# A decoder layer whose C rows start at another offset from the states they multiply

### Which function is being tuned?

```python
def step(h, ins):
    d_t, B_t, C_t, u_t = ins
    dA = jnp.exp(d_t[:, :, None] * A)
    h = h * dA + (d_t * u_t)[:, :, None] * B_t[:, None, :]
    y = jnp.einsum('bds,bs->bd', h, C_t)
    return (h, y)
```

### What was edited?

The slots of `c_rows` move by 14 words, and two further words are left free behind them, so that all buffers carved after it in this stage (`da_ring`, `h_ring`, `g` and the rest) move by 16 words. The arena grows by 12 words, from 41540 to 41552. The other carvings of the arena (memory and attention, experts) begin anew and keep their offsets. `HALF` is 512.

```diff
-        WORDS = 41540
+        WORDS = 41552
         arena = sb("arena", [P, WORDS])
...
         uT = carve(2 * JT * DI).rearrange("p (u j d) -> p u j d", u=2, j=JT)
+        carve(14)
         c_rows = by_ring(carve(4 * HALF))
+        carve(2)
         da_ring = by_ring(carve(6 * HALF))
         h_ring = by_ring(carve(8 * HALF))
```

### Where does the old version spend its time?

How to read it: one execution, slowest core, us unless ns; L and a number is a source line. 1 busy time by engine, 2 the same in 40 slices (tenths; PEclk the granted TensorE clock), 3 DMA queues, 4 the chain that set the end, 5 groups by cost and what they waited for, 6 DMA issues and landing times.

```text
span 3804.0 us, 45601 instructions
## 1 busy us (share of the span) xinstructions
PE 2862.1 (75%) x15274; PEld 2092.5 (55%) x15275; DVE 2344.1 (62%) x3190; ACT 1933.3 (51%) x3239; POOL 1890.0 (50%) x1807
## 2 busy tenths in 40 slices
PE   3787777787787987777777777777988179999930
PEld 2666556566565554565555665565565146666620
DVE  4877778778784434787777787785333123333338
ACT  4776777776673324767766867764223011111100
POOL 2777677677685010687766777776110510100042
PEclk8888999999899987889998999999998589999975
DMA  5010011011012010001100111111002111311022
GB/s 212 29 33 30 29 31 32 29 32 37 32 43 65 1 34 23 23 31 30 33 29 26 34 31 34 33 41 39 26 23 92 68 46 61 116 62 60 32 65 80
DMA packets 100973, 171.52 MB, mean 45 GB/s; under 512 B 14514, under 2 KB 52658, under 8 KB 100786
## 3 DMA queue, kind: packets, MB, share of 16 engines
q1 hardware_dynamic: 82066, 119.38, 9.9%
q0 software_dynamic: 15392, 47.99, 3.4%
q10 hardware_dynamic: 3328, 1.76, 0.2%
HBM read 126.75 MB, written 42.34 MB: 44 GB/s over the span
## 4 chain that ended last, share of the span: by engine, by line
PE 49%; DVE 21%; issue 12%; ACT 8%; POOL 8%; DMA 2%; SPq 0%; another core or an unknown queue 0%; DVEq 0%; POOLq 0%; ACTq 0%
PE psD L1056 16%; PE psD L1378 6%; PE psD L1152 6%; DVE arena L1580 6%; POOL arena L703 6%; PE psA L1172 4%; DVE arena L1528 3%; DVE arena L1561 2%; PE psD L1121 2%; PE psD L1255 2%; PE psA L1056 2%; PE psA L1230 2%; DVE arena L1565 2%; ACT arena L894 2%; ACT arena L904 1%
## 5 line engine op out<-in xcount | busy, mean ns | idle before, releaser
L703 POOL TENSOR_TENSOR arena<-arena 128x512 f32<-128x512 f32 x1024 | 1319.2, 1314 | 10.5 <-POOL carry L699 0.2
L1152 PE MATMUL psD<-ident,arena 128*128 128x128 f32 x4096 | 702.8, 298 | 450.2 <-DVE arena L1580 372.5
L1152 PEld LDWEIGHTS psD<-ident,arena 128*128 128x128 f32 x4096 | 493.4, 150 | 713.6 <-DVE arena L1580 425.4
L904 ACT ACTIVATE arena<-arena,negA 128x512 f32<-128x512 f32 x1024 | 717.0, 711 | 54.2 <-DVE arena L1580 53.8
L1580 DVE TENSOR_TENSOR_SCAN arena<-arena,carry,psD 128x512 f32<-128x512 f32 x512 | 637.5, 1269 | 150.1 <-PE psA L1172 136.4
L1580 DVE TENSOR_TENSOR_SCAN arena<-arena,psD 128x512 f32<-128x512 f32 x512 | 609.9, 1210 | 160.7 <-PE psA L1172 141.6
L1172 PE MATMUL psA<-ident,arena 128*128 128x128 f32 x4096 | 661.2, 287 | 9.5 <-POOL arena L703 9.5
L894 ACT ACTIVATE arena<-arena,bc 128x512 f32<-128x512 f32 x768 | 546.2, 712 | 174.9 <-PE psD L1152 174.6
L1172 PEld LDWEIGHTS psA<-ident,arena 128*128 128x128 f32 x4096 | 520.9, 150 | 13.1 <-POOL arena L703 13.1
L687 POOL TENSOR_SCALAR arena<-arena,bc 128x512 f32<-128x512 f32 x256 | 186.9, 730 | 536.5 <-PE psD L1152 519.8
L1056 PE MATMUL psD<-arena 128*128 128x512 f32 (+4 forms) x776 | 335.7, 568 | 45.4 <-POOL strip L647 30.5
(11 more groups left out here) (214 smaller groups left out, 3758.9 us busy)
## 6 DMA issues: line engine op xcount, KB each, us to landing
arena<-c_dram SPq DMA_DIRECT2D x256, 256.0 KB, 3.1
arena<-in_W POOLq DMA_DIRECT2D x16, 1024.0 KB, 7.6
xs_dram<-arena SPq DMA_DIRECT2D x20, 512.0 KB, 6.9
arena<-xs_dram SPq DMA_DIRECT2D x71, 128.0 KB
ys_dram<-arena POOLq DMA_DIRECT2D x70, 128.0 KB, 2.0
arena<-in_x SPq DMA_DIRECT2D x8, 1024.0 KB, 7.3
o_dram<-arena SPq DMA_DIRECT2D x32, 128.0 KB, 3.0
arena<-o_dram SPq DMA_DIRECT2D x4, 1024.0 KB, 5.6
```

Source lines behind the costliest of these rows:

```text
L703: pool.tensor_tensor(h_ring[:, c % H_SLOTS, :], h_ring[:, c % H_SLOTS, :], c_rows[:, v % C_SLOTS, :], ALU.mult).then_inc(c_weighed, 1)
L904: act.activation(da_ring[:, c % DA_SLOTS, :], dt[:, i % 2, f, :], ACT.Exp, scale=negA[:, f, n:n + 1]).then_inc(da_ready, 1)
L1152: mm = pe.transpose(psD[:, c % FILL_BANKS, j * P:(j + 1) * P], g[:, (c // KI) % 2, j, c % KI * P:(c % KI + 1) * P], ident[:, :])
```

### How long did it take before?

| | |
|---|---|
| median of 3 runs | 3793.13 us (3785.04 to 3797.67) |
| profiled execution | 3805.45 us, span 3804.0 us |
| TensorE matmul busy | 2862.1 us, 75% of the span |
| VectorE busy | 2344.1 us, 62% |
| ScalarE busy | 1933.3 us, 51% |
| GpSimd busy | 1890.0 us, 50% |
| mean granted TensorE clock | 0.892 of full speed |
| line 703 (`weigh_c`) | 1024 executions, from 95.4 us to 2634.2 us of the span |

### What was expected?

No engine was taken as full in the Mamba scan; the last chain ran 49% through TensorE, 6% through GpSimd's multiplication. One sixth of 181 us saved gave about 31 us, plus some for freer states and offset: 3757 us, range 3695 to 3798.

### Did it help?

The edit saved 1.0% of the run time.

The changed kernel takes 3751.55 us (median, 3744.78 to 3760.42) against 3790.53 us beside it: a ratio of 0.9897, 95% interval 0.9869 to 0.9926, 39 us less. All later lines of the program have moved by two: line 703 is now 705, 687 is 689, 1152 is 1154, 1580 is 1582.

The account below looks back on a forecast made before the run.

Parts of the forecast that it names:

- The mechanism: Mamba scan: only the duration of GpSimd's multiplication of state by C row changes; nothing is added, removed or reordered.
- The size of the term: GpSimd's multiplication in the Mamba scan: 177 ns less for 512 elements, mean 1314 to about 1137 ns, 181 us less work.
- Level: Operands of GpSimd's multiplication a multiple of 2048 bytes apart; the sums priced this at 709 ns for 2048 elements.
- The share of it that counts: GpSimd's multiplication on the chain that ended last: 6%, 228 of 1319.2 us, about one sixth, making 181 us worth about 31.
- most of it would be lost as more waiting: GpSimd before its multiplications: most of the 181 us is off the path, lengthening its 519.8 us wait for TensorE's fill.
- the scan would wait less for TensorE's sums: Mamba scan: earlier sums by TensorE shorten the scan's wait for them, 278.0 us before the change.
- The way to the other side: GpSimd's multiplication: rows 8 bytes short read worse than level, 177 ns more each, 31 us on top, 3824 us; slower: chance 0.08.

### Why was the prediction right?

**The mechanism.** The prediction was that nothing but the duration of GpSimd's multiplication of a state by its row of C would change, because the two operands no longer start level. That is the main cause: the median multiplication fell from 1276 to 1092 ns and the time from 3790.53 to 3751.55 us. Three runs separate the place of the two operands against each other from that of all else. With all the moved buffers shifted by 64 bytes together, so that the operands are level again, the multiplication took 1276 ns and the kernel 3787.71 us. With rows 8 bytes short of level but the states at another address than in the change, it took 1093 ns and 3753.06 us. And with rows exactly 64 bytes short it took 1273 ns and 3796.15 us, as if nothing had been changed. Whether the distance counts, or that one operand starts beside a multiple of 64 bytes, no run tells apart: no run moved both by 8 bytes together.

**The size of the term.** It was taken from two sums of another stage over 2048 elements, one with level operands (4519 ns) and one 1096 bytes off (3810 ns): 177 ns for 512 elements. The chip gave 184 ns in the median and 193 ns in the mean (1314 to 1121). 1096 bytes are 17 times 64 and 8 more, so the instruction that served as the model had an offset of 8 bytes from a multiple of 64, as the change has on the other side; that was luck. Two instructions of the same kind in one trace, alike but for the addresses, were a sound price.

**"Level" was read too narrowly.** The prediction spoke of multiples of 2048 bytes. By that rule rows 64 bytes short would have been cheap; they took 1273 ns. Distances of 0 and 64 bytes were dear, 8 bytes and 1096 bytes cheap; others were not tried.

**The share of it that counts.** One sixth of the multiplications lay on the chain that ended last, so 181 us of GpSimd work were put at 31 us, and a few more were added; 3757 us was forecast and 3751.55 us came. That most of it would be lost as more waiting was right: GpSimd's wait for TensorE's fill, which puts the next products into PSUM for the scan, grew from 519.8 to 657.9 us. That the scan would wait less for TensorE's sums did not show: 278.0 us became 274.5 us, and 281.2 us in the run with rows 8 bytes short at another address.

**The step that was missing.** The sum had one way, through GpSimd's own time. There is a second. VectorE's operations on two buffers in SBUF take 0.66 to 0.72 us alone and up to 1.79 us beside a multiplication, and a shorter multiplication holds most of them up for less: VectorE was busy for 2325.0 us instead of 2344.1 us, and TensorE waited 345.1 us instead of 372.5 for VectorE's scans before its fills. Three runs show that GpSimd's own time is not the only way, and the last of them that this one moves the end. With the changed offsets and a 64-word copy before each multiplication GpSimd had as much work as before the change (1897.1 against 1890.0 us), VectorE was busy 54 us less, and the kernel took 3734.19 us, 60 us less. With a fill of 176 words in the copy's place it was 39 us of VectorE and 28 us of time, against 39 us of time for the change alone with only 19 us of VectorE; so the one does not simply follow the other. And with level operands and each multiplication cut in two, GpSimd worked 172 us more, VectorE was busy 51 us less, TensorE waited 73 us less for the scans, and the kernel took 3765.90 us, 29 us less.

The Trainium skill, "SBUF — State Buffer", section "SBUF: two separate sides", says that GpSimd and VectorE share a pair of ports which one of them holds for a whole instruction, and that a VectorE operation with two inputs in SBUF needs it against a GpSimd operation that reads SBUF. The trace agrees: 0.72 against 1.79 us for the same predicated copy, and the scan, with one input in SBUF, lies between 1248 and 1283 ns for all its 512 executions that start from a state carried over.

**What stays open.** First, TensorE's clock. The mean granted clock of an execution was 0.894 to 0.900 in the four of the changed kernel and 0.887 to 0.896 in 41 of the kernel before, whose times went down from 3803.10 us at 0.887 to 3779.69 us at 0.896. At 0.894 and 0.895 the changed kernel took 3760.42 and 3754.91 us, the one before 3783.90 to 3785.28 and 3782.22 us: 24 to 27 us less at an equal clock. Whether the rest of the 39 us comes with the shorter waits or on its own is not shown. The gain in the Mamba stages does not hang on the clock: the first of them took 1091.4 us with level operands at a clock of 0.92 and, with rows 64 bytes short, at 0.91, and 1068.8 us with the change at 0.92.

Second, how the 39 us divide between the two ways. If a microsecond of VectorE's busy time and a microsecond of GpSimd's had fixed prices, the two runs with halved multiplications (-50.8 and +172.3 us for 29.2 us; -77.2 and -21.4 us for 86.9 us) would give 1.08 and 0.15. By these the change's -19.1 and -198.5 us are worth 21 and 30 us, 51 in all where 39 were measured. The run with copies fits (57 for 60), those with fills do not (40 for 22 with 80 words, 43 for 28 with 176). So the fixed prices do not hold, and two fifths of the gain by VectorE (21 of 51) is a rough estimate that leaves the clock out; why they fail is not shown. That the near hit of 3757 us came from the one-sixth share alone, with the other way left out, is partly luck.

**The way to the other side.** The fear was that 8 bytes short might be read worse than level. It is not: 1092 against 1276 ns.

### What carries over to other kernels?

Where GpSimd combines two buffers, look at where the two operands start modulo 64 bytes: two words of padding between rings that were all multiples of 64 bytes apart made a 512-element float32 multiplication 14% shorter (1276 to 1092 ns) at no cost. If the trace holds the same instruction at two distances, it gives the price beforehand. And count what a GpSimd instruction's length does to VectorE's operations beside it, apart from GpSimd's own load: here cutting a multiplication in two brought 29 us although it gave GpSimd 172 us more to do, and with the offset 87 us in all.

### What did the runs show of the hardware that was not expected?

- The price of a two-operand GpSimd instruction depends on where the operands start: distances of 0 and 64 bytes short of a multiple of 2048 gave medians of 1276 and 1273 ns, 8 bytes short gave 1092 and 1093 ns.
- More work on GpSimd can make the kernel faster. A copy of 64 words before each multiplication took 276 us of GpSimd in all, and the kernel went from 3751.55 us with the change alone to 3734.19 us (ratios to the kernel before 0.9897 and 0.9842).
- Both engines stand, and which of them does can be shifted. With the halved multiplications at the change's offset most of VectorE's operations ran at their own length (the predicated copy's median 742 ns, 1313 ns in the kernel before), while some of GpSimd's halves stood: median 637 ns, mean 669 ns, longest 1825 ns.
- A VectorE operation with one input buffer, too, can stand beside GpSimd's multiplication: the test for small values takes 394 ns at the least and up to 1496 ns in the kernel before.
